# Two-layer graph network: collecting the products of a seven-product scheme by whole-bank additions

### What is the reference?

```python
# x: (8192, 64), adj: (8192, 8192), weights 64 x 64, all float32
def layer0(x, adj, weight):
    return (adj @ x) @ weight

def layer1(g_data, g_adj, W):
    a = g_adj + eye(n)
    deg = a.sum(axis=1)
    dinv = where(deg > 0, deg ** -0.5, 0.0)
    return ((dinv[:, None] * a * dinv[None, :]) @ g_data) @ W

x = layernorm(x + layer0(x, adj, L0_gnn_weight))
x = layernorm(x + layer1(x, adj, L1_gnn_W))
return x
```

### What was edited?

The seven products of a layer are placed anew in the quarters of the D and E banks, so that `combine` can add a whole D bank at once. ScalarE copies the other products out of the banks: four copies of one product into the target (`agg_sb` or `held`), three of another and three more into a new tile `spread`, ten copies for each layer. VectorE then makes three additions of 128 partitions and one of 32 for each layer, in place of eight of 32. The first layer is combined as before, after the last `sums` of the block; the second layer is combined right after the addition that ends the first layer. The order of the products in `direct` and `sums` follows the new places, and `sums` waits for the last two quadrant sums after two products, where it was eight. The feature combinations are made for two batches (four chunks) in one call, after `sum_quads` of the batch before last. One fill use of each block moves to its first batch.

```diff
@@ -49,7 +49,8 @@
 BATCH = 2
 SLOTS = 17
 X_SLOTS = 2
-T_BUFFERS = 3
+MIX_BUFFERS = 2
+MIX_CHUNKS = 4
 TURN_LAG = 2
 FIRST_FILL = 7
 SECOND_FILL = 1
@@ -63,8 +64,11 @@
 ONE, KEPT, AGAIN, TURN = 3, 4, 5, 6
 D_BANK, E_BANK = (7, 1), (0, 2)
 
-P1, P2, P4 = (0, 2), (1, 3), ((2, 3), (0, 1))
-P3, P5, P6, P7 = (1, 3), (3, 1), (0, 2), (2, 0)
+
+P2, P3, P4, P7 = 0, 1, 2, 3
+P1, P5, P6 = (1, 3), 0, 2
+EXTRA = (3, 1)
+PIECES = 10
 
 
 def make_plan(blocks, per_block):
@@ -143,12 +147,12 @@
             first = [take(fill, 1) for _ in kept]
             fill = [use for n, one in enumerate(first) for use in (kept[n], *one)] + fill
         batches = b * per_block // BATCH
-        left = sum(use[0] == "use" for use in fill) - (LAST_FILL if b == last else 0)
+        left = sum(use[0] == "use" for use in fill) - (LAST_FILL if b == last else 0) - 1
         for n in range(batches):
             step("direct", b, n)
             if n:
                 step("sums", b, n - 1)
-            fill_with(take(fill, (n + 1) * left // batches - n * left // batches))
+            fill_with(take(fill, (n + 1) * left // batches - n * left // batches + (n == 0)))
         if batches:
             step("sums", b, batches - 1)
             steps.append(("combine", b))
@@ -289,7 +293,9 @@
 
         held = sb("held", [P, 2, COLS])
 
-        mixes = sb("mixes", [P, T_BUFFERS, 4, 2, BATCH, QUARTER])
+        mixes = sb("mixes", [P, MIX_BUFFERS, 4, 2, MIX_CHUNKS, QUARTER])
+
+        spread = sb("spread", [P, 2, COLS])
         mixed = work[:, 0:BT * D].rearrange("p (t d) -> p t d", d=D)
         squares = work[:, BT * D:2 * BT * D].rearrange("p (t d) -> p t d", d=D)
 
@@ -328,8 +334,9 @@
         chunk_used = sem("chunk_used")
         quads_summed = sem("quads_summed")
         features_mixed = sem("features_mixed")
-        firsts_copied = sem("firsts_copied")
-        combined = sem("combined")
+        pieces_copied = sem("pieces_copied")
+        spread_zero = sem("spread_zero")
+        spread_read = sem("spread_read")
         folds_done = sem("folds_done")
         folds_copied = sem("folds_copied")
         consts_copied = sem("consts_copied")
@@ -361,9 +368,10 @@
 
             return slice(QUARTER * q, QUARTER * q + QUARTER)
 
-        def mix_of(i, which):
-
-            return mixes[:, i % T_BUFFERS, which]
+        def mix_of(i, which, layer, u):
+
+            block, chunk = divmod(i * BATCH + u, MIX_CHUNKS)
+            return mixes[:, block % MIX_BUFFERS, which, layer, chunk]
 
         def half(a):
 
@@ -436,43 +444,54 @@
 
             def direct(i, n, slots_of, first, last):
 
-                for u, s in enumerate(slots_of):
-                    c = n * BATCH + u
-                    for layer in range(2):
-                        for k, where in enumerate((P1, P2)):
-                            product(D_BANK[layer], where[layer],
-                                    yz[:, layer, c * CHUNK_TILES + k, 0:QUARTER],
-                                    slots[:, s, k, 0:COLS], first and u == 0,
-                                    last and u == BATCH - 1)
-                pe.wait_ge(features_mixed, 4 * i + 4)
-                for layer in (1, 0):
+                def p1(u, layer):
+                    product(E_BANK[layer], P1[layer],
+                            yz[:, layer, (n * BATCH + u) * CHUNK_TILES, 0:QUARTER],
+                            slots[:, slots_of[u], 0, 0:COLS], first and u == 0,
+                            last and u == BATCH - 1)
+
+                def p2(u, layer, bank, q, begins, ends):
+                    product(bank[layer], q,
+                            yz[:, layer, (n * BATCH + u) * CHUNK_TILES + 1, 0:QUARTER],
+                            slots[:, slots_of[u], 1, 0:COLS], first and begins, last and ends)
+
+                def p4(u, layer, bank, q, begins, ends):
+                    return product(bank[layer], q, mix_of(i, 3, layer, u),
+                                   slots[:, slots_of[u], 1, COLS:2 * COLS],
+                                   first and begins, last and ends)
+
+                p2(0, 0, D_BANK, P2, True, False)
+                p1(0, 0)
+                pe.wait_ge(features_mixed, 4 * (i * BATCH // MIX_CHUNKS) + 4)
+                p4(0, 1, D_BANK, P4, True, False)
+                p1(0, 1)
+                p2(1, 0, D_BANK, P2, False, True)
+                p1(1, 0)
+                p4(1, 1, D_BANK, P4, False, True)
+                p1(1, 1)
+                p2(0, 1, D_BANK, P2, True, True)
+                p2(1, 1, E_BANK, EXTRA[1], True, True)
+                p4(0, 0, D_BANK, P4, True, True)
+                return p4(1, 0, E_BANK, EXTRA[0], True, True)
+
+            def sums(i, slots_of, first, last):
+
+                for layer in range(2):
                     for u, s in enumerate(slots_of):
-                        mm = product(D_BANK[layer], P4[layer][u], mix_of(i, 3)[:, layer, u],
-                                     slots[:, s, 1, COLS:2 * COLS], first, last)
-                return mm
-
-            def sums(i, slots_of, first, last):
-
-                pe.wait_ge(quads_summed, 4 * i + 2)
-                for u, s in enumerate(slots_of):
-                    for layer in range(2):
-                        product(E_BANK[layer], P5[layer], mix_of(i, 0)[:, layer, u],
-                                slots[:, s, 1, COLS:2 * COLS], first and u == 0,
-                                last and u == BATCH - 1)
-                        product(E_BANK[layer], P7[layer], mix_of(i, 1)[:, layer, u],
-                                slots[:, s, 0, COLS:2 * COLS], first and u == 0,
-                                last and u == BATCH - 1)
-                pe.wait_ge(quads_summed, 4 * i + 4)
-                for u, s in enumerate(slots_of):
-                    tile = (batches[i][1] * BATCH + u) * CHUNK_TILES
-                    for layer in range(2):
-                        product(E_BANK[layer], P6[layer], mix_of(i, 2)[:, layer, u],
-                                slots[:, s, 0, 0:COLS], first and u == 0,
-                                last and u == BATCH - 1)
-                        mm = product(E_BANK[layer], P3[layer],
-                                     yz[:, layer, tile + 1, QUARTER:2 * QUARTER],
-                                     slots[:, s, 1, 0:COLS], first and u == 0,
-                                     last and u == BATCH - 1)
+                        tile = (batches[i][1] * BATCH + u) * CHUNK_TILES + 1
+                        begins, ends = first and u == 0, last and u == BATCH - 1
+                        if layer == 0 and u == 0:
+                            pe.wait_ge(quads_summed, 4 * i + 2)
+                        product(E_BANK[layer], P5, mix_of(i, 0, layer, u),
+                                slots[:, s, 1, COLS:2 * COLS], begins, ends)
+                        product(D_BANK[layer], P7, mix_of(i, 1, layer, u),
+                                slots[:, s, 0, COLS:2 * COLS], begins, ends)
+                        if layer == 0 and u == 0:
+                            pe.wait_ge(quads_summed, 4 * i + 4)
+                        product(E_BANK[layer], P6, mix_of(i, 2, layer, u),
+                                slots[:, s, 0, 0:COLS], begins, ends)
+                        mm = product(D_BANK[layer], P3, yz[:, layer, tile, QUARTER:2 * QUARTER],
+                                     slots[:, s, 1, 0:COLS], begins, ends)
                 return mm
 
             def turn(layer, b, n):
@@ -481,7 +500,7 @@
                 if n:
                     pe.wait_ge(rows_read, n)
                 if layer == 1 and b:
-                    pe.wait_ge(combined, b)
+                    pe.wait_ge(spread_read, 2 * b - 1)
                 if layer == 2:
                     for q in range(HT):
                         mm = pe.transpose(turn_ps[:, 0, q * P:(q + 1) * P],
@@ -517,7 +536,7 @@
                     if emptied:
                         pe.wait_ge(agg_copied, emptied)
                     if first and bank in D_BANK + E_BANK:
-                        pe.wait_ge(combined, BLOCKS - 1)
+                        pe.wait_ge(spread_read, 2 * (BLOCKS - 1))
                     mm = use(layer, bank, slots_of[0], c, first, last)
                 else:
                     _, b, n = step
@@ -527,7 +546,7 @@
                             z_known += 1
                             pe.wait_ge(z_ready, z_known)
                         if first and b > 1:
-                            pe.wait_ge(combined, b - 1)
+                            pe.wait_ge(spread_read, 2 * (b - 1))
                         if first:
                             pe.wait_ge(rows_read, ones_turned[b - 1])
                         mm = direct(n_direct, n, slots_of, first, last)
@@ -578,13 +597,22 @@
                     b = step[1]
                     act.wait_ge(chunk_used, n_stream)
                     act.wait_ge(halves_turned, 2 * n_end)
-                    for q in range(2):
```

(87 more changed lines are left out.)

### What did one profiled run look like?

The page is one execution under the profiler, slowest core; times in us unless marked ns, Lnnn a source line. Parts: engine busy times, 40 slices in busy tenths (PEclk is TensorE's granted clock), DMA queues, the critical chain, the costliest instruction groups (busy, mean ns, idle before and its releaser), DMA issues.

```text
span 925.4 us, 17692 instructions
## 1 busy us (share of the span) xinstructions
PE 891.5 (96%) x8032; PEld 284.0 (31%) x8032; DVE 525.1 (57%) x903; ACT 51.1 (6%) x113; POOL 0.2 (0%) x4
## 2 busy tenths in 40 slices
PE   7997799899999999999999999999999999999996
PEld 4331233223333333333333333233323233333331
DVE  3100341545457663874759748588864977763553
ACT  2100100000000000000100010000010000000121
POOL 0000000000000000000000000000000000000000
PEclk9999999999999999999999999999999999999999
DMA  9999999999999989999899996999979999999994
GB/s 352 422 419 422 421 420 421 420 420 420 421 384 422 420 360 382 399 420 422 316 422 385 397 408 257 408 379 395 398 274 391 402 382 401 398 405 420 421 422 202
DMA packets 50907, 362.09 MB, mean 391 GB/s; under 512 B 5648, under 2 KB 5776, under 8 KB 7312
## 3 DMA queue, kind: packets, MB, share of 16 engines
q1 hardware_dynamic: 49680, 358.86, 95.1%
q10 hardware_dynamic: 1152, 2.10, 0.6%
HBM read 358.84 MB, written 2.10 MB: 390 GB/s over the span
## 4 chain that ended last, share of the span: by engine, by line
PE 77%; DMA 16%; DVE 5%; ACT 1%; issue 1%; SPq 0%; DVEq 0%; ACTq 0%
PE banks_ps L423 72%; DMA slots<-adj_chunks 15%; PE banks_ps L414 3%; DVE agg_sb L711 2%; DVE held L711 2%; PE banks_ps L487 1%; PE banks_ps L493 1%; ACT held L585 0%; ACT agg_sb L582 0%; DVE work L758 0%; DMA work<-params 0%; DVE g L769 0%; DVE agg_sb L805 0%; DVE work L766 0%; DVE g L781 0%
## 5 line engine op out<-in xcount | busy, mean ns | idle before, releaser
L423 PE MATMUL banks_ps<-slots,yz 128*32 128x512 f32 x5952 | 708.4, 593 | 18.0 <-DMA slots<-adj_chunks 13.6
L423 PEld LDWEIGHTS banks_ps<-slots,yz 128*32 128x32 f32 x5952 | 204.5, 110 | 422.3 <-issue 379.9
L423 PE MATMUL banks_ps<-slots,mixes 128*32 128x512 f32 x1792 | 252.1, 592 | 0.0
L693 DVE TENSOR_TENSOR slots<-slots 128x1024 f32<-128x1024 f32 x56 | 68.5, 1224 | 111.0 <-PE banks_ps L423 110.8
L423 PEld LDWEIGHTS banks_ps<-slots,mixes 128*32 128x32 f32 x1792 | 71.3, 110 | 168.1 <-issue 162.1
L711 DVE TENSOR_TENSOR agg_sb<-agg_sb,banks_ps 32x512 f32<-32x512 f32 x56 | 38.4, 686 | 73.1 <-ACT held L585 71.5
L698 DVE TENSOR_TENSOR slots<-slots 128x1024 f32<-128x1024 f32 x56 | 68.6, 1225 | 1.9
L696 DVE TENSOR_TENSOR slots<-slots 128x1024 f32<-128x1024 f32 x56 | 68.6, 1225 | 1.9
L694 DVE TENSOR_TENSOR slots<-slots 128x1024 f32<-128x1024 f32 x56 | 68.2, 1219 | 0.0
L727 DVE TENSOR_TENSOR g<-banks_ps,g 128x512 f32<-128x512 f32 x8 | 5.5, 692 | 93.0 <-PE banks_ps L493 93.0
L711 DVE TENSOR_TENSOR held<-held,banks_ps 32x512 f32<-32x512 f32 x56 | 38.3, 684 | 1.8
(11 more groups left out here) (62 smaller groups left out, 180.9 us busy)
## 6 DMA issues: line engine op xcount, KB each, us to landing
slots<-adj_chunks SPq DMA_DIRECT2D x340, 1024.0 KB, 11.4
slots<-xT_halves SPq DMA_DIRECT2D x4, 512.0 KB, 6.8
out<-g ACTq DMA_DIRECT2D x8, 256.0 KB, 7.3
work<-params SPq DMA_DIRECT2D x1, 224.0 KB, 2.7
```

What stands on the lines that cost most here:

```text
L423: return pe.matmul(banks_ps[quarter(q), bank, :], stationary, moving, start=first, stop=last)
L693: v.tensor_tensor(a22, a21, a22, ALU.add).then_inc(quads_summed, 1)
```

### What were the times without the change?

| what | before |
|---|---|
| median of 3 runs | 926.6 us (926.42 to 927.37) |
| profiled execution, its own time | 927.19 us |
| its span in the profile | 925.4 us |
| TensorE busy | 891.5 us (96%) |
| VectorE busy | 525.1 us (57%) |
| ScalarE busy | 51.1 us (6%) |
| DMA | 362.09 MB, mean 391 GB/s |
| granted TensorE clock | 0.998 |

### Did it help?

Change in run time: +0.4%.

| what | before | after |
|---|---|---|
| median of 6 runs | 926.71 us | 930.53 us (929.66 to 931.64) |
| ratio, 95% interval | | 1.004 (1.003 to 1.0049) |
| span of the profiled execution | 925.4 us | 929.9 us |
| mean granted TensorE clock in it | 0.998 | 0.993 |
| ScalarE busy | 51.1 us | 115.5 us |

What follows compares the result with a forecast made beforehand. The prediction took the path to stay on TensorE, except three detours, from about 190 us, with DMA also full from 820 us. Sum: 926.6 - 2.9 (removed waits) + 3.6 (new wait) = 927.3 us, range 924.0 to 931.0 us.

Steps and rivals of the forecast that it cites:

- the price of the new wait: Last block, next product opening a bank: TensorE stands for 0.69 + 4 x 0.71 us, about 3.6 us with signals.
- stalls of TensorE at the last two quadrant sums: Way to slower: six waits for VectorE's last two sums each become stalls of about 0.7 us, 931.5 us; slower 0.35.
- The removed waits: Turns of the first layer in three blocks: ready near 7.3 us instead of 13.8 us, so all 2.9 us go.
- The price of the batches: Products in the batches: same number, every four in a row in four different quarters, so price per product unchanged.
- Full engines on both sides: Around the last block's wait: TensorE full from 700 us, DMA from 820 us, so nothing absorbs the 3.6 us.

### Why the time came out slower than the sum

**Main cause, shown.** In the last block the next product that opens a bank, any bank of the scheme, waits for both layers' combinations, and the second layer's now comes after the addition that ends the first layer. TensorE stands still for 3.67 us there, and then runs 32 instructions in 6.21 us, 5.2 us of that at a granted clock of 0.50, where at full clock 64 take 7.00 us. The place costs 3.7 + 2.7 = 6.4 us in the profiled execution. With the wait narrowed to the one layer whose bank is opened, and all else as changed, the kernel took 925.52 us (before on the same chip 927.02 us), with TensorE running on at a granted clock of 1.00. That is 5.0 us less than the 930.53 us of the changed kernel and not 6.4 us: in the traces the turn came 6.9 us earlier, 0.5 us of it by an earlier start, and 0.9 us was lost again at the end, in waiting for the last loads. With only such a wait put into the kernel before, it took 931.92 us, 4.9 us more.

**The step that failed: the price of the new wait.** The prediction found the wait, its place, and its length: 3.6 us by the additions' durations, 3.67 us measured. It took the length for the whole price. The granted clock behind it was missing from the sum: 2.7 us in the changed kernel's profiled execution, and 1.6 and 1.8 us where idle times of 3.68 and 2.23 us were put into the kernel before (32 instructions in 5.12 and 5.34 us, against 3.50 us).

**The range held partly by luck.** The measured 930.53 us lies within the forecast range of 924.0 to 931.0 us. But the upper part of the range was there for another cause, stalls of TensorE at the last two quadrant sums, which didn't come. The cause that came, the lower clock, was not among those named.

**The removed waits.** That all three waits of TensorE at a turn of the first layer would go, 2.9 us, was right. The first layer was ready 7.5 us after its first copy (817.14 to 824.65 us); 7.3 us was forecast. That ScalarE now copies for 64 us more costs nothing visible: it runs beside products that keep TensorE full. With the new wait narrowed, the 2.9 us and the 1.2 us of the next paragraph should leave a gain of 1.7 us; 1.5 us was measured.

**The price of the batches.** The prediction took the products' price as unchanged, and named the earlier wait for the last two quadrant sums as the strongest way to a slower time. The sum was wrong by a part of this: the stretches of 10 and 12 batches, without the turns, took 73.69 and 85.70 us after 73.29 and 85.31 us, and with the narrowed wait the block with 14 batches lost 0.40 us too, 1.2 us in all. It was far less than the 4.2 us feared (six stalls of 0.7 us) and shows nowhere as idle TensorE, only as weight loads that no longer start together: 39.37 us busy from 478 to 551 us where it was 21.89 us. The new order of the products is not the reason: with the narrowed wait and the order of quarters of the direct step, the weight loads were still busy for 37.87 us, and the time was the same (925.45 us after 925.52 us). The blocks with 4, 6 and 8 batches run the same code, and their products took 59.36, 64.51 and 67.94 us before and after. There no weight load waited for VectorE's last sum; in the blocks with 10, 12 and 14 batches weight loads waited for it, and the beginning of the disorder coincides with that sum within 0.06 us. So the wait that now stands between products of one group of four, where the sum comes late, is the likely reason; its cost was not isolated.

**The sum again**, by the two profiled executions: -2.9 (waits at turns) + 1.2 (batches) + 3.7 (idle) + 2.7 (clock) + 0.65 (a later start: the turn at 202.28 us came at 202.93 us; in the kernel with the narrowed wait it came at 202.44 us, so the change doesn't bring this) - 0.75 (at the end the kernel before waited for its last loads: its lead of 5.18 us at the turn at 837.24 us had shrunk to 4.43 us at 917.01 us) = 4.6 us, against 4.5 us measured between the spans. The medians differ by 3.8 us. So nothing of the size of the main cause is left unexplained.

**Full engines on both sides.** The argument that nothing absorbs the wait, since TensorE is fully busy from 700 us and DMA is full from 820 us, held up to that 0.75 us.

### What carries over to other kernels?

When a step is moved to a later place, look for every wait that was written for its old place, above all one that covers several buffers with one threshold: here one product waited for a combination that does not read its bank, and narrowing the threshold turned 0.4% slower into 0.2% faster. Price a new idle time of TensorE in a full stretch as its length plus what the lower clock behind it takes; here 1.6 to 2.7 us came on top of 2.2 to 3.7 us in the profiled executions. For the idle time of 2.2 us the median over nine runs rose by 2.5 us only, so the addition need not come in every execution. And read the granted clock by stretch, since busy time hides this loss.

### What did the hardware show that was not expected?

After an idle time of 2.23 us, in the profiled execution, the granted clock fell to 0.50, although TensorE had been busy without a break for 140 us before. It fell 1.2 us after TensorE had gone on, so the fall need not lie in the idle time. The waits at the turns of the kernel before, 1.0 us each, brought no fall (granted clock 1.00 on both sides). The price of the fall varied between executions: 32 instructions took 6.21, 5.12 and 5.34 us behind idle times of 3.67, 3.68 and 2.23 us, so two idle times of the same length differed by 1.1 us in what followed. The place of the low level explains it: TensorE worked at 0.50 for 5.2, 3.0 and 3.4 us, half of which is 2.6, 1.5 and 1.7 us, against 2.7, 1.6 and 1.8 us lost. With the first, the clock fell 1.6 us before TensorE went on; with the second 0.4 us before; with the third 1.2 us after.

Four quarters of TensorE that fall out of step can stay so for a long time: weight loads were busy for 54% of a stretch of 73 us instead of 30%, and the whole stretch cost only 0.4 us more.
